# A small mask moved from SBUF to PSUM, and one GpSimd subtraction issued as four

### Which function is being tuned?

```python
h = NUM_HEADS                                              # 16
q = _split_heads(query_antecedent @ Wq, h) * d_head ** (-0.5)
k = _split_heads(memory_antecedent @ Wk, h)
v = _split_heads(memory_antecedent @ Wv, h)
logits = jnp.einsum('bhqd,bhkd->bhqk', q, k) + bias
weights = jax.nn.softmax(logits, axis=-1)
x = jnp.einsum('bhqk,bhkd->bhqd', weights, v)
...
ws = 1.0 / jnp.clip(jnp.mean(jnp.abs(w)), 1e-05, None)     # ternary weights, made during the attention
wq = w + jax.lax.stop_gradient(jnp.clip(jnp.round(w * ws), -1.0, 1.0) / ws - w)
```

### What does the change do?

The mask `own_range` becomes a slice of four columns of PSUM bank 7, and the multiplication reads it there. GpSimd's subtraction of a block is issued as four operations of 128x512 elements, of which the last signals. Buffers, loads and the order of the work stay.

```diff
-        own_range = sb("own_range", [P, RANGES], F32, region_r)
...
+        own_range = psum[:, 7, 3 * P + 64:3 * P + 64 + RANGES]
...
                 dve.tensor_tensor(masked[:, s % 2, :, :],
                                   top[:, s % 2, :].rearrange("p (o j) -> p o j", o=1).broadcast_to([P, RANGES, QUAD]),
-                                  own_range[:, :].rearrange("p (a o) -> p a o", o=1).broadcast_to([P, RANGES, QUAD]),
+                                  own_range.rearrange("p (a o) -> p a o", o=1).broadcast_to([P, RANGES, QUAD]),
                                   ALU.mult).then_inc(*top_masked.made(s))
...
-            dve.tensor_reduce(own_range[:, :], ident[:, :].rearrange("p (a q) -> p a q", a=RANGES), AX.X, ALU.add)
+            dve.tensor_reduce(own_range, ident[:, :].rearrange("p (a q) -> p a q", a=RANGES), AX.X, ALU.add)
...
-                pool.tensor_tensor(ctx_part[:, buffer, 1, :, :], ctx_raw[:, buffer, 1, :, :],
-                                   ctx_part[:, buffer, 0, :, :].bitcast(F32),
-                                   ALU.subtract).then_inc(*ctx_low_g.made(i))
+                for k in range(DT):
+                    low = pool.tensor_tensor(ctx_part[:, buffer, 1, k, :], ctx_raw[:, buffer, 1, k, :],
+                                             ctx_part[:, buffer, 0, k, :].bitcast(F32), ALU.subtract)
+                low.then_inc(*ctx_low_g.made(i))
```

### Where does the old version spend its time?

How to read it: one execution, slowest core, us unless ns; L and a number is a source line. 1 busy time by engine, 2 the same in 40 slices (tenths; PEclk the granted TensorE clock), 3 DMA queues, 4 the chain that set the end, 5 groups by cost and what they waited for, 6 DMA issues and landing times.

```text
span 960.2 us, 22420 instructions
## 1 busy us (share of the span) xinstructions
PE 901.9 (94%) x9506; PEld 745.3 (78%) x9506; DVE 639.4 (67%) x1256; ACT 502.0 (52%) x988; POOL 215.9 (22%) x216
## 2 busy tenths in 40 slices
PE   8999999999999999979999957879999999999996
PEld 7887877877877877857877824635799999999995
DVE  6379988888886788877788865866631213466551
ACT  4545665666685566755556634688210112455551
POOL 3011053101260210540210104787010210111100
PEclk9999999999999999989999958999899999999999
DMA  9445574333451233631132380000299946999921
GB/s 331 142 142 173 169 246 138 91 101 103 155 196 34 67 119 97 201 104 53 38 114 89 112 321 7 1 0 13 96 385 387 362 160 221 326 376 349 339 72 15
DMA packets 76173, 154.73 MB, mean 161 GB/s; under 512 B 5416, under 2 KB 9000, under 8 KB 75552
## 3 DMA queue, kind: packets, MB, share of 16 engines
q1 hardware_dynamic: 73952, 148.40, 44.9%
q0 software_dynamic: 2112, 4.80, 2.1%
HBM read 140.24 MB, written 11.90 MB: 158 GB/s over the span
## 4 chain that ended last, share of the span: by engine, by line
PE 62%; DVE 18%; DMA 6%; POOL 5%; issue 5%; ACT 3%; SPq 1%; POOLq 0%; DVEq 0%; ACTq 0%
PE psum L2041 12%; DVE prob L574 6%; PE psum L2056 6%; PE psum L447 5%; PE psum L368 4%; PE psum L470 4%; PE psum L370 4%; DVE probT L583 4%; PE psum L369 4%; PE psum L347 3%; PE psum L349 3%; PE psum L348 3%; DVE raw_piece L636 3%; ACT prob L740 2%; PE psum L2073 2%
## 5 line engine op out<-in xcount | busy, mean ns | idle before, releaser
L740 ACT ACTIVATE prob<-prob,shift 128x512 f32<-128x512 f32 x256 | 181.7, 711 | 92.2 <-DVE shift L595 92.1
L809 POOL TENSOR_TENSOR ctx_part<-ctx_raw,ctx_part 128x2048 fp32r<-128x2048 f32 x24 | 111.8, 4659 | 405.8 <-ACT ctx_part L693 405.8
L574 DVE CUSTOM_DVE_ANT_0 prob<-psum,biasmap 128x512 f32<-128x512 f32 x256 | 161.3, 686 | 46.6 <-PE psum L447 46.5
L368 PE MATMUL psum<-wv_hi,ctx_part 128*128 128x256 f32 x512 | 150.5, 294 | 0.0
L583 DVE STREAM_TRANSPOSE probT<-prob 128x2048 f32<-128x2048 f32 x64 | 147.5, 2304 | 1.1 <-ACT prob L740 0.8
L370 PE MATMUL psum<-wv_hi,ctx_part 128*128 128x256 f32 x512 | 144.7, 283 | 0.6 <-issue 0.6
L369 PE MATMUL psum<-wv_lo,ctx_part 128*128 128x256 f32 x512 | 144.7, 283 | 0.0
L2041 PE MATMUL psum<-xT,wring 128*128 128x128 f32 (+3 forms) x1024 | 134.0, 291 | 0.4 <-ACT xT L2395 0.4
L2041 PEld LDWEIGHTS psum<-xT,wring 128*128 128x128 f32 x1024 | 130.4, 191 | 1.8 <-ACT xT L2395 0.7
L368 PEld LDWEIGHTS psum<-wv_hi,ctx_part 128*128 128x128 f32 x512 | 97.8, 191 | 27.7 <-issue 26.0
L347 PE MATMUL psum<-ctx_part,wk_hi 128*128 128x512 f32 x240 | 99.7, 415 | 0.5 <-DVE ctx_part L532 0.5
(11 more groups left out here) (258 smaller groups left out, 1482.5 us busy)
## 6 DMA issues: line engine op xcount, KB each, us to landing
wring<-in_w SPq DMA_DIRECT2D x64, 1024.0 KB, 9.2
ctx_raw<-in_ctx_t SPq DMA_DIRECT2D x27, 1024.0 KB, 5.1
raw_piece<-in_w_gate_t SPq DMA_DIRECT2D x16, 512.0 KB, 4.8
ternary_weights<-ternary_piece SPq DMA_DIRECT2D x21, 256.0 KB, 2.1
raw_piece<-in_w_down_t SPq DMA_DIRECT2D x10, 512.0 KB, 5.1
raw_piece<-in_w_gate_t SPq DMA_DIRECT2D x8, 384.0 KB, 3.6
ternary<-ternary_weights SPq DMA_DIRECT2D x1, 2816.0 KB, 11.4
raw_piece<-in_w_i_t SPq DMA_DIRECT2D x4, 512.0 KB, 4.4
```

What stands on the lines that cost most here:

```text
L368: pe.matmul(place, keys_of(0, k), wv_hi[:, k, columns], start=(k == 0), stop=False)
L574: dve.tensor_tensor_reduce(places_of(s)[:, j, :], psum[:, j, :], biasmap[:, (s % BLOCKS) * BANK:(s % BLOCKS + 1) * BANK], 1.0, HIGHEST, AL ...
L740: exp = act.activation(places_of(s)[:, j, :], places_of(s)[:, j, :], ACT.Exp, bias=shift[:, s % 2, j:j + 1], scale=-1.0, accum_out=sums[:, ...
L809: pool.tensor_tensor(ctx_part[:, buffer, 1, :, :], ctx_raw[:, buffer, 1, :, :], ctx_part[:, buffer, 0, :, :].bitcast(F32), ALU.subtract).t ...
```

### How long did it take before?

| | before |
|---|---|
| time, median of 3 runs | 961.96 us (960.83 to 962.94) |
| the profiled execution's own time, its span | 962.78 us, 960.2 us |
| TensorE matmuls, busy | 901.9 us, 94% of the span |
| VectorE, ScalarE, GpSimd, busy | 639.4, 502.0, 215.9 us |
| GpSimd's subtraction (line 809) | 24 times, 4.66 us each |
| the mask (line 588): fastest, median, slowest | 0.174, 0.175, 3.686 us |
| 62 masks from 60 to 572 us | 20.7 us |
| the clip (line 639), shape 128x768, at 278 us | 0.56 us |
| TensorE's weight load waited for the low part of a block | 0.8 us, once |

### What happened to the run time?

Faster: a run takes 1.7% less time than it did.

The changed kernel takes 944.36 us (median of 4 runs, 942.93 to 949.14) where the kernel before, in the runs beside it, takes 962.42 us (4 runs, 960.83 to 962.94). The ratio is 0.983 with a 95% interval of 0.9802 to 0.9859: faster by 18 us, or 1.7%. The profiled execution took 944.3 us, its span is 942.3 us.

The account below looks back on a forecast made before the run. TensorE was taken to set the pace from 60 to 540 us, so only its waits count. Long wait -6.6, smaller waits -2.5, clock -2.5, price +1.1 make -10.5 us: 951.5 us, range 946.5 to 957.

Parts of the forecast that it names:

- A lock between the two engines that an operand in PSUM avoids: VectorE's SBUF-only mask and clip wait for GpSimd's subtraction; a PSUM operand brings every mask back to about 0.18 us.
- The long wait: TensorE's 6.8 us wait at one maximum's mask, behind the held clip and mask, goes: -6.6 us.
- The clock comes back: TensorE's clock, granted at 0.92 over the 40 us after the 6.8 us wait, mostly recovers: -2.5 us.
- The wait at 281 us and smaller ones like it: TensorE's wait at the mask at 281 us (1.5 us) and similar smaller waits go: -2.5 us.
- The price: Four operations' fixed cost on GpSimd and a slightly slower mask read from PSUM in the last turns: +1.1 us.
- After 572 us nothing changes but the start: What follows at 572 us should start earlier by as much as the forecast gain, -10.5 us.
- The clip would still cost 4.3 us without the split: Without four shorter subtractions, line 639's clip still costs some 4.3 us at the 6.8 us wait; with them, about 1.2.

### Why was the prediction right about the holds and wrong in its sum?

Forecast were 951.5 us in a range of 946.5 to 957; the kernel takes 944.36 us, below the range.

The main cause of the gain: two kinds of VectorE's operations, the mask's multiplication with both inputs in SBUF and the scaling and clipping of the weights (lines 636 and 639) in SBUF, were held while GpSimd's subtraction ran, and those holds made TensorE wait. What they cost is read from how much earlier than before the masks that follow them began. Three that followed one another around 407 to 422 us (a mask by 0.95 us, the clip of line 639 by 4.3 us, the next mask by 3.5 us) cost 8.58 us; putting the mask in PSUM alone gave exactly these 8.58 us back, and the subtraction in four pieces alone 7.87 us. Six holds of line 636, by 2.8 to 4.2 us each, cost 4.1 us more, and only the split gives them back: with four pieces alone the same stretches gained 3.4 us, with the mask alone nothing.

Point by point:

- *A lock between the two engines that an operand in PSUM avoids.* Right for the mask. In the kernel before, each mask that began inside a subtraction was held (0.33 to 3.69 us against 0.175). With the mask in PSUM and the subtraction whole, six began inside one and took 0.170 to 0.173 us. All of VectorE's operations in the kernel before that began inside a subtraction and had an operand in PSUM ran at their usual time, and so did two operations with all operands in SBUF: the reduction of line 612, which has one input (at most 1.22 us inside and 1.21 outside), and the transposition of line 583, which has one too. Six transpositions began inside a subtraction, and no one of the 64 took over 2.312 us:

```profile
L583 DVE STREAM_TRANSPOSE probT<-prob x64: 2298/2304/2312, 59.7 to 581.6; 128x2048 f32<-128x2048 f32 x64
```

  So "both read and write SBUF alone", as the prediction read the held rows, is not enough for a hold. The Trainium skill, SBUF — State Buffer, section "Who interferes with whom", says that an operation of VectorE with two SBUF inputs, or in a mode that uses both its ports, such as a tensor_scalar may enter, contends with a GpSimd instruction that reads SBUF, for a port pair that one side holds for a whole instruction, and that a reduction on trn2 never does. The traces agree: the mask and the two tensor_scalar lines were held to the end of the subtraction or piece, and the reduction never was.
- *The long wait, 6.6 us.* Right in size: 6.8 us.
- *The clock comes back, 2.5 us.* A little too much. TensorE stood still from 415.8 to 422.3 us, the granted clock was at half rate (1.2 of 2.4 GHz) over most of the 7 us after 420, and the matmuls of lines 347 to 349 followed one another every 0.43 us there instead of every 0.23. The stretch from 407 to 434 us gained 8.58 us in all, so what is left for the clock is 8.58 - 6.8 = 1.8 us, or 2.2 us if the wait is taken from the row of the matmuls and not from that of the weight loads:

```profile
PE psum L458 <- DVE masked L588: 6.4, 1, 6.4
```

- *The wait at 281 us and smaller ones like it, 2.5 us.* This is the step that failed: the term was mis-sized. The masks at 274, 281 and 534 us gave 1.26 + 0.42 = 1.7 us, but the six holds of line 636 gave 1.35 + 1.01 + 1.78 = 4.1 us, together 5.8 us against the forecast 2.5. The prediction took its small terms from TensorE's waits at the mask and named line 636 only as something that four pieces would cap. The mean of that line, 1487 ns where the median is 735, pointed to some (1487 - 735) x 26 = 19.6 us of holds.
- *The price, 1.1 us.* It was not paid: TensorE waited for no low part from GpSimd after, though the subtraction took 5.41 instead of 4.66 us, and the mask read from PSUM took 171 ns against 175. With sixteen pieces and 7.7 us a block the time still was 947 us, with one such wait of 0.8 us; with four pieces and the mask left in SBUF there were three, 2.5 us together.
- *After 572 us nothing changes but the start.* In the profiled executions 2.2 us were gained there, where no instruction was changed. The clock granted in the 50 us from some 3.5 us after the last mask was 0.91 before and 0.95 after:

```profile
575.00:625.00 50.00, 41.19 (x407) 28.11 (x406) 33.60 (x66) 27.17 (x57) 28.89 (x65) 0.91 0.02 4
```

```profile
559.00:609.00 50.00, 40.01 (x411) 28.54 (x414) 34.55 (x67) 28.56 (x60) 29.96 (x66) 0.95 0.02 4
```

  That is 0.04 x 50 = 2.0 us of full clock. How much of it is owed to the change stays open: the four runs of the changed kernel differ by 6.2 us with mean granted clocks of 0.984 to 0.978 (942.93 us at 0.984, 949.14 us at 0.978), and with the subtraction in two pieces the profiled execution lost 4.4 us in the same part of the kernel.
- *The clip would still cost 4.3 us without the split.* Wrong. With the mask alone line 639 took at most 0.70 us: the clip had been caught only because the mask ahead of it had been held by 0.95 us, and so its pair started later.

The sum, forecast against the profiled executions: long wait 6.6 against 6.8, clock 2.5 against 1.8, the smaller holds 2.5 against 5.8, price -1.1 against 0, after 572 us 0 against 2.2, and 1.3 us in the first 182 us that no term covered. 10.5 became 17.9 us. Not all of the 1.3 us is the change's: with the subtraction in two and in sixteen pieces only 0.6 us came in that stretch. Without the two unforeseen parts (2.2 and 1.3 us), of which no run shows how much the change owns, the gain would be 14.4 us and the time some 948 us, inside the range. The smaller holds are the largest part of the miss, 3.3 of 7.4 us.

### What carries over to other kernels?

Where GpSimd works beside VectorE, compare the slowest instruction of every VectorE line with its median, not only the lines that the bottleneck waits for: a line that is held and never named in the waits still moves all that follows it. Moving one of the mask's two inputs to PSUM took it out of the contention altogether (six that began inside a whole subtraction took 0.17 us); cutting GpSimd's operation caps each hold, but one instruction of VectorE can be caught by each piece, so that a pair of conversions (the scaling and the clipping of one piece of the weights) took 5.66 us beside one whole subtraction, still 5.25 beside two halves, and 3.05 beside four quarters. And a short hold that costs nothing can be the cause of a long one: do one part of a change alone before giving each part a share of the gain.

### What was not expected of the hardware?

- VectorE and GpSimd alternated at each instruction in the change: with quarters both conversions of a pair (lines 636 and 639) were caught, each behind one piece (line 636 for 0.3 to 1.1 us, line 639 for 0.96), and GpSimd's four pieces took up to 5.92 us together where 5.04 us is usual.
- A GpSimd subtraction costs 4646 ns for 2048 columns, 2467 for 1024, 1353 for 512 and 480 for 128. From the last two comes an estimate of (1353 - 480) / 384 = 2.3 ns a column and some 190 ns for the operation itself, with whatever VectorE held it up included.
- A wait of TensorE of 6.8 us was followed by several us at half the clock, which put about 2 us on top of it. In the kernels without that wait no fall of the clock is recorded near that place.
